# Gated attention outputs: transposed on chip in each step, stored transposed, loaded plainly

**Profiler page.** How to read it: one execution, slowest core, us unless ns; L and a number is a source line. 1 busy time by engine, 2 the same in 40 slices (tenths; PEclk the granted TensorE clock), 3 DMA queues, 4 the chain that set the end, 5 groups by cost and what they waited for, 6 DMA issues and landing times.

```text
span 1976.8 us, 32756 instructions; the slowest of 8 cores (1970.1 to 1976.8 us)
## 1 busy us (share of the span) xinstructions
PE 1926.1 (97%) x9157; PEld 875.8 (44%) x9343; DVE 1035.8 (52%) x1812; ACT 850.1 (43%) x1334; POOL 582.9 (29%) x835
## 2 busy tenths in 40 slices
PE   7999999999999999998999999999999999999997
PEld 3444444444444444444444444444444444444443
DVE  2567787777876777763222464032651306622245
ACT  3566765666667666742333113423034240232312
POOL 3322232222322364452460012900027200246001
PEclk9999999999999999999999999999999999999998
DMA  9956573557644464499941577222873208751133
GB/s 153 174 163 176 171 197 109 133 155 215 199 143 137 124 185 130 145 216 211 215 139 52 118 223 166 91 86 55 244 197 101 86 1 223 227 146 44 43 94 120
DMA packets 205787, 287.02 MB, mean 145 GB/s; under 512 B 111808, under 2 KB 150976, under 8 KB 203392
## 3 DMA queue, kind: packets, MB, share of 16 engines
q1 hardware_dynamic: 201712, 263.53, 48.1%
q0 software_dynamic: 3904, 21.40, 6.8%
HBM read 220.03 MB, written 60.82 MB: 142 GB/s over the span
## 4 chain that ended last, share of the span: by engine, by line
PE 91%; DMA 3%; issue 2%; DVE 2%; ACT 1%; SPq 1%; another core or an unknown queue 1%; POOL 0%; DVEq 0%; ACTq 0%; POOLq 0%
PE r L911 11%; PE r L807 11%; PE r L690 10%; PE r L783 10%; PE r L946 9%; PE o L911 6%; PE r L890 5%; PE o L946 5%; PE psc L911 3%; PE o L890 3%; PE pt L911 3%; PE r L857 2%; PE o L837 2%; PE pt L946 2%; PE psc L946 2%
## 5 line engine op out<-in xcount | busy, mean ns | idle before, releaser
L807 PE MATMUL r<-wts,mem 128*128 128x512 bf16 x1002 | 243.3, 382 | 7.5 <-DMA cols<-bfc 4.6
L619 POOL TENSOR_SCALAR lnc<-lnc 128x1 f32<-128x1 f32 x64 | 14.1, 221 | 768.7 <-DVE lnc L1363 626.0
L783 PE MATMUL r<-wts,mem 128*128 128x512 bf16 x980 | 233.9, 379 | 0.9
L911 PE MATMUL r<-mem,wts 128*128 128x512 bf16 x1004 | 229.9, 379 | 1.9 <-ACT wts L1101 0.9
L690 PE MATMUL r<-mem,wts 128*128 128x512 bf16 x988 | 226.1, 379 | 4.2 <-ACT mem L1041 1.9
L946 PE MATMUL r<-mem 128*128 128x512 bf16 x721 | 215.6, 379 | 1.4 <-DMA mem<-wpj_s 0.6
L1324 DVE TENSOR_TENSOR mem<-wts,mem 128x512 bf16<-128x512 bf16 x192 | 84.5, 458 | 247.4 <-ACT mem L1101 202.4
L601 POOL TENSOR_SCALAR cols<-cols 128x1 f32<-128x1 f32 x128 | 29.4, 230 | 521.8 <-ACT mem L1050 521.6
L1262 DVE SCALAR_TENSOR_TENSOR mem<-mem,cols,r 128x512 bf16<-128x512 bf16 x224 | 157.2, 743 | 31.0 <-PE r L857 29.5
L1095 ACT ACTIVATE mem<-mem,lnc 128x1024 f32<-128x1024 f32 (+1 forms) x33 | 40.0, 1214 | 299.0 <-POOL lnc L625 299.0
L570 POOL TENSOR_SCALAR mem<-mem,cols 128x128 bf16<-128x128 bf16 x240 | 145.7, 619 | 51.7 <-DVE mem L1152 40.2
(11 more groups left out here) (142 smaller groups left out, 3157.1 us busy)
## 6 DMA issues: line engine op xcount, KB each, us to landing
mem<-wpj_s SPq DMA_DIRECT2D x108, 512.0 KB, 4.6
mem<-WfcT SPq DMA_DIRECT2D x64, 512.0 KB, 5.2
mem<-WpjT SPq DMA_DIRECT2D x64, 512.0 KB, 5.1
og_s<-mem SPq DMA_DIRECT2D x128, 128.0 KB, 5.5
mem<-xin SPq DMA_DIRECT2D x32, 512.0 KB, 7.3
wts<-wo_s SPq DMA_DIRECT2D x32, 512.0 KB, 8.8
y<-mem SPq DMA_DIRECT2D x31, 512.0 KB, 4.0
mem<-Wo SPq DMA_DIRECT2D x16, 512.0 KB, 5.9
```

The costliest lines, as they stand in the source:

```text
L783: mm = e.matmul(out=R[0][:], lhsT=x0[:, k * 512 + c * 128:k * 512 + (c + 1) * 128], rhs=wv[:, h * 4096 + k * 512:h * 4096 + (k + 1) * 512] ...
L807: mm = e.matmul(out=R[1][:], lhsT=x0[:, k * 512 + c * 128:k * 512 + (c + 1) * 128], rhs=wg[:, h * 4096 + k * 512:h * 4096 + (k + 1) * 512] ...
L911: mm = e.matmul(out=bank[o % 4][:], lhsT=wfc[:, k * 4096 + o * 128:k * 4096 + (o + 1) * 128], rhs=x1T[t % 2][:, k * 512:(k + 1) * 512], st ...
```

**Starting point.**

- median of 3 runs: 1978.4 us (1976.86 to 1979.56)
- the profiled execution, its time: 1978.32 us
- its span in the profile (slowest core; cores 1970.1 to 1976.8): 1976.8 us
- TensorE (PE) busy: 1926.1 us, 97%
- VectorE (DVE) busy: 1035.8 us, 52%
- ScalarE (ACT) busy: 850.1 us, 43%
- GpSimd (POOL) busy: 582.9 us, 29%
- chain of work that ended last: PE 91%, DMA 3%, issue 2%, DVE 2%
- DMA moved: 287.02 MB, mean 145 GB/s
- first and last store of a gated output: issued at 48.4 and 914.4 us

**Computes.**

```python
o = gla_chunked(q, k, v, gk)                  # per head, 512 values per token
g = (h @ Wg).reshape(B, L, NH, HDV)
rms = o * rsqrt(mean(o * o, axis=-1) + EPS)
o = rms * g_norm_w * (g * sigmoid(g))         # the gated output, 2048 values per token
x = layernorm(x + o.reshape(B, L, 2048) @ Wo) # the output projection contracts over these 2048
...
h = gelu(qat_lora_linear(x, W_fc, ...)); x = layernorm(x + qat_lora_linear(h, W_proj, ...))
```

**Modification.**

`og_s` is laid out with the 2048 values on 128 partitions. In each attention step a DMA on the SP queue transposes the gated output from its buffer into one of two new buffers (`ogt`) on the chip, and signals `so`. One step later the SP queue waits for that transpose and stores the result to `og_s`, signalling `st0` or `st1`; a transpose waits until the store two steps before it has landed. `load_og` becomes a plain DMA, and waits for the stores by `st`.

```diff
@@ -32,7 +32,7 @@
 
 SEMS = """
 const nbl kfcl mskl wg1 wg2 wg2c lorl lorb xta0 xta1 xt0 xt1 wq0 wk0 wqk1 wqk2 wqk3 wv0 wv1 wv2 wv3 wg_0 wg_1 wg_2 wg_3
-ql0 ql1 ql2 ql3 qs0 qs1 qs2 qs3 qc0 qc1 so0 so1 so2 so3 sc_dma wo_l0 wo_l1 bpj_l wpl
+ql0 ql1 ql2 ql3 qs0 qs1 qs2 qs3 qc0 qc1 so0 so1 so2 so3 st0 st1 sc_dma wo_l0 wo_l1 bpj_l wpl
 wf0 wf1 wf2 wf3 wf4 wf5 wf6 wf7 oga_0 oga_1 oga_2 oga_3 ogb_0 ogb_1 ogb_2 ogb_3 xd0 xd1 xd2 xd3
 x_00 x_01 x_02 x_03 x_10 x_11 x_12 x_13 x_20 x_21 x_22 x_23
 ys_00 ys_01 ys_02 ys_03 ys_10 ys_11 ys_12 ys_13 ys_20 ys_21 ys_22 ys_23
@@ -217,7 +217,7 @@
     wo_s = scratch("wo_s", [128, 16384])
     wfc_s = scratch("wfc_s", [128, 32768])
     wpj_s = scratch("wpj_s", [128, 57344])
-    og_s = scratch("og_s", [NTOK, 2 * D])
+    og_s = scratch("og_s", [128, NT * 8192])
 
     xv = w["xin"].rearrange("(n p) c -> p n c", p=128)
     yv = yout.rearrange("(n p) c -> p n c", p=128)
@@ -262,6 +262,7 @@
         qb = [mem[:, a:a + 1024] for a in (41984, 43008, 55296, 56320)]
         cb = [mem[:, a:a + 1536] for a in (51200, 57344)]
         cx = [mem[:, a:a + 1024] for a in (58880, 59904)]
+        ogt = [mem[:, 52736:53248], mem[:, 60928:61440]]
         lor = mem[:, 44032:49152]
         wgk2, t1a, msk0 = mem[:, 49152:50176], mem[:, 50176:50688], mem[:, 50688:51200]
 
@@ -359,9 +360,9 @@
                 e.dma_start(out=dst, in_=qb[slot]).then_inc(s["qs%d" % slot], 16)
 
             def load_og(t, j):
-                e.dma_start_transpose(out=og2[t % 2][:, j * 2048:(j + 1) * 2048].rearrange("p (k n) -> p k n", n=128),
-                                      in_=og_s[t * 512 + j * 128:t * 512 + (j + 1) * 128, :]
-                                      ).then_inc(s["og%s_%d" % ("ab"[t % 2], j)], 16)
+                a = t * 8192 + j * 2048
+                e.dma_start(out=og2[t % 2][:, j * 2048:(j + 1) * 2048], in_=og_s[:, a:a + 2048]
+                            ).then_inc(s["og%s_%d" % ("ab"[t % 2], j)], 16)
 
             def load_x1t(t, j):
                 e.wait_ge(s["ac_xb"], 4 * t + j + 1)
@@ -387,6 +388,12 @@
                 c0, c1 = (0, 1024) if dh is None else (dh * 512, (dh + 1) * 512)
                 e.dma_start(out=yv[:, 4 * t + j, c0:c1], in_=xr[t % 3][:, j * 1024 + c0:j * 1024 + c1]
                             ).then_inc(s["ys_%d%d" % (t % 3, j)], 16)
+
+            def store_ogt(z):
+                t, c, h = tch(z)
+                a = t * 8192 + c * 2048 + h * 512
+                e.wait_ge(s["so%d" % (z % 4)], 16 * (z // 4 + 1))
+                e.dma_start(out=og_s[:, a:a + 512], in_=ogt[z % 2]).then_inc(s["st%d" % (z % 2)], 16)
 
             for g in range(NS + 2):
                 if g == 8:
@@ -416,10 +423,13 @@
                     e.dma_start(out=lor[96:112, 4096:5120], in_=lor[32:48, 4096:5120]).then_inc(s["lorb"], 16)
                 if g >= 2:
                     z = g - 2
-                    t, c, h = tch(z)
+                    if z >= 1:
+                        store_ogt(z - 1)
                     e.wait_ge(s["ve_og"], z + 1)
-                    e.dma_start(out=og_s[t * 512 + c * 128:t * 512 + (c + 1) * 128, h * 512:(h + 1) * 512],
-                                in_=og[z % 4]).then_inc(s["so%d" % (z % 4)], 16)
+                    if z >= 2:
+                        e.wait_ge(s["st%d" % (z % 2)], 16 * (z // 2))
+                    e.dma_start_transpose(out=ogt[z % 2].rearrange("p (k n) -> p k n", n=128),
+                                          in_=og[z % 4]).then_inc(s["so%d" % (z % 4)], 16)
                 if 118 <= g < 126:
                     i = g - 118
                     if i == 0:
@@ -437,17 +447,18 @@
                 if 119 <= g < 127 and g % 2 == 1:
                     j = (g - 119) // 2
                     e.wait_ge(s["ve_q"], 128)
-                    for i in range(4):
-                        e.wait_ge(s["so%d" % i], 16 * 4)
+                    for i in range(2):
+                        e.wait_ge(s["st%d" % i], 16 * 8)
                     load_og(0, j)
+            store_ogt(NS - 1)
             e.wait_ge(s["pe_o"], NS)
             e.wait_ge(s["gp_ks"], nst(NS - 1))
             load_x(0, 1)
             load_x(0, 3)
             e.wait_ge(s["pe_kv"], 2 * nst(NS - 1))
             e.wait_ge(s["ve_og"], NS)
-            for i in range(4):
-                e.wait_ge(s["so%d" % i], 16 * 32)
+            for i in range(2):
+                e.wait_ge(s["st%d" % i], 16 * 64)
             load_og(1, 0)
             load_og(1, 1)
             e.wait_ge(s["pe_g"], NS)
```

**Effect.** The kernel now needs 1.3% more time.

| | before | after |
|---|---|---|
| median of all four runs | 1979.0 us | 2006.1 us |
| the three runs that the ratio takes | 1976.9 to 1979.6 us | 2001.4 to 2006.4 us |
| ratio after / before, 95% interval | | 1.0133 [1.0108, 1.0157] |
| profiled execution, its time | 1978.32 us | 2005.83 us |
| its span on the slowest core (all cores) | 1976.8 us (1970.1 to 1976.8) | 2004.3 us (1996.0 to 2004.3) |

One run of each kernel fell in a slower state of the chip (2217.3 and 2296.5 us), and the ratio leaves it out.

What follows compares the result with a forecast made beforehand. The prediction took TensorE to bound the kernel where the change acts; minus 3.3, minus about 1 of 1.8, plus 0 to 1 us for scattered delays gave about minus 4 us, 1974 us, between 1970 and 1994.

Steps and rivals of the forecast that it cites:

- The DMA engines are half to two thirds busy in most of the attention stage, so the added work should hide.: Attention stage: the transpose and store added in each of 128 steps should hide beside the DMA traffic.
- the term of 0 to 1 us for scattered delays: Allowance in the forecast's sum for scattered delays: plus 0 to 1 us.
- The estimate of 1.7 to 2 us for a transpose of 128x512: Added on-chip transpose in each attention step: 1.7 to 2 us, estimated from 3.3 us for 128x1024 and 6.8 for 128x2048.
- The gain at the seam: Between attention and output projection: TensorE's waits for weights and last state update shorten, minus 3.3 and about 1 us.
- The other wait, for the last state update: Seam between attention and output projection: of TensorE's 1.8 us wait for this update, about 1 us would be won.
- The plain loads of the later tiles: The 28 later transposing loads become plain too; they released no wait of TensorE, so nothing was counted.
- The way to the slower side: SP queue: stores wait for transposes, weights leave late, 0.4 us in half of 128 steps, 25 us; chance of slower 0.30.

**Why the prediction was wrong.**

The forecast was about 4 us faster, 1974 us in a range of 1970 to 1994; the kernel became about 26 us slower, 2006.1 us.

**The main cause.** The loss comes from the on-chip transposes of the first two attention steps. They are issued at 48.7 and 72.6 us, while the weight loads of the GpSimd queue keep the DMA engines full, and land 23.4 and 29.5 us later; the plain stores which they replace landed in 9.1 and 11.5 us. The second one left about 13.5 us after its input was ready, because ahead of it in the SP queue stood the store of the first result, which waited for the first transpose. Four steps later the output buffers are wanted again, and ScalarE, VectorE and TensorE stand still in turn, TensorE for 24.1 us; then it ran 2.75 us behind at a granted clock of 0.50 (1.2 GHz). With only the first 16 of the 128 steps transposed on chip the kernel was 1.0115 [1.0099, 1.0131] times as long as before, against 1.0133 for the whole change; with only those 16 left without a transpose (stored as they are, so that their outputs are not the right ones) it was 1.0016 [1.0005, 1.0027].

**Why they are slow there.** On the median of the eight cores steps 4 to 12 took 56.2 us before and 79.4 us after. With a plain copy of the same bytes in 1 KB pieces in place of the early transposes they took 64.6 us, with one in 256-byte pieces 78.4 us. So of the 23.2 us about 8.4 go to a further transfer with its wait in the chain, about 13.8 to the small pieces, and about 1 to the transposing itself, which is within the scatter of the cores (78.6 to 81.2 us with the transposes, 78.1 to 79.4 us with the 256-byte copies). Each of the two kernels with copies ran once. The DMA traffic of the stretch says how the pieces cost:

```profile
q0 software_dynamic: 1687, 9.54, 81.6%
```

This is the GpSimd queue (q0, the weights and one token tile) in the changed kernel between 40 and 110 us: 1687 pieces, 9.54 MB, 81.6% of 16 engines' time. From that I estimate that one of its pieces holds an engine for 0.816 x 70 us x 16 / 1687 = 0.54 us. The transpose has about 500 pieces, some 32 for each engine, the copy in 1 KB pieces 8; the first landed in 23.4 us, the second in 9.4 us, that is by estimate 0.58 us for each piece more, about the time of one weight piece. The Trainium skill, "DMA: Bandwidth & Descriptors", section "Queues, rings and completion order", says that each DMA engine takes the queues in turn and moves a group of descriptors from one before it goes on to the next. The traces agree that a transfer with more pieces waits through more of the other queue's traffic (9.4 us with some 8 pieces for an engine, 23.4 and 23.8 us with some 32); whether a turn is one piece or a group, no run here tells apart.

**"The DMA engines are half to two thirds busy in most of the attention stage, so the added work should hide."** This is the step that failed. It holds for the stretch that it describes: from 200 to 800 us the DMA share rose from 0.56 to 0.69 and steps 12 to 119 took 747.7 us before and 747.6 us after. But the same row of busy tenths begins with two nines, the first 99 us, and the first stores leave at 48.4 us. The average was read where the exception decided. In the sum this is the term of 0 to 1 us for scattered delays: it came to one delay of about 25 us, 2.1 us of it in steps 0 to 4 and 23.2 us in steps 4 to 12 on the median core. The two stretches also differ in whose traffic it is. From 200 to 800 us most of it was in the queue of the SP transfers (q1), and the GpSimd queue (q0), which had 81.6% from 40 to 110 us, had 4.9%; no run separates this from the share itself:

```profile
q1 hardware_dynamic: 89790, 100.93, 63.9%
q0 software_dynamic: 720, 5.24, 4.9%
```

**The estimate of 1.7 to 2 us for a transpose of 128x512, from 3.3 us for one of 128x1024.** The quickest took 2.4 us, the median from 200 to 800 us was 4.2 us, and the two that matter took 23.4 and 29.5 us. What the estimate left out is the other queue: the 3.3 us are the median of transposes issued between 945 and 1761 us, when the GpSimd queue moved nothing, and even these took 3.0 to 12.9 us.

**The gain at the seam, 3.3 us for the weights of the output projection and 1 us more.** It did not come: TensorE's wait for these weights was 2.8 us after, on the slowest core. The transposing loads were indeed gone from the queue, but the last load of these weights now stands in it behind on-chip transposes and their stores, and left no earlier: 1.6 us before the output projection began, where it had been 2.4 us. First the slowest core of before (L384 is the load, L890 the projection), then that of after (L385 and L901):

```profile
904.82 1.50 SPq L384 DMA_DIRECT2D wts<-wo_s  x1
...
907.22 1.89 PE L890 MATMUL r<-wts,mem 128*128 128x512 bf16 x8
```

```profile
933.27 0.56 SPq L385 DMA_DIRECT2D wts<-wo_s  x1
...
934.89 1.89 PE L901 MATMUL r<-wts,mem 128*128 128x512 bf16 x8
```

Besides, the 3.3 us were the slowest core's own. Of the eight cores before, three waited there at all, for 3.3, 1.4 and 0.4 us, so that there was little to gain on the others; after the change five waited, for 0.7 to 3.1 us. The other wait, for the last state update, was 1.4 to 1.8 us on all eight cores before and 1.4 to 1.7 us after. With the first tile stored without a transpose the median core's span was 1973.3 us, before it was 1973.7 us.

**The plain loads of the later tiles, counted as nothing.** About right: from the last attention step to the end the median core took 1062.7 us before and 1063.3 us after, within the scatter of the cores (1061.8 to 1063.8 and 1062.4 to 1066.6 us).

**The way to the slower side.** It named 2003 us, close to the 2006.1 us measured, from a delay of 0.4 us in half of the 128 steps, with VectorE waiting for late weight pieces. That a store's wait for the transpose before it holds the queue did come true, by 13.5 us at the second step; but the loss came once, through an output buffer: in the trace the lag is 27.31 us at step 12 and 27.19 us at step 119. The size was met by chance.

**What stays open.** The kernel with the first tile stored without a transpose is still 1 to 5 us slower than before, and in some runs with on-chip transposes single cores lose a few us between steps 12 and 119 (up to 756.1 us, where the kernel before needed at most 750.4 us; 4.2 us of that was a wait of TensorE for the next token tile). The time is that of the slowest of eight cores, so such scatter adds to it. What singles out a core wasn't tried, nor whether more output buffers, or a transpose issued ahead of the earlier store, would have hidden the slow landings of the first steps.

**What to carry to other kernels.**

Before a transfer is put into every step of a loop, look at the first steps by themselves: while initial weight loads fill the DMA engines, a transfer that frees a buffer can take far longer than later on (here 23.4 and 29.5 us, against a median of 4.2 us), and an average of the DMA share over the stage doesn't show it. There, count pieces, not bytes, and keep such transfers out of the stretch (with the first 16 steps stored and loaded the old way about 7 of the 26 us were left); more buffers may help too, which no run here tried. A wait on the page of the slowest core is a gain only if the other cores have it too.

**What the runs showed of the hardware.**

An on-chip transpose of 128x512 and a plain on-chip copy of the same bytes in 256-byte pieces behaved alike beside a full weight queue: 23.4 and 23.8 us to landing for the first of each; the same copy in 1 KB pieces needed 9.4 us. With the weight queue empty the transpose took 2.4 us. A standstill of TensorE of 24 us was paid beyond its length: the granted clock was 0.50 (1.2 GHz) when it began again, and work that took 3.03 us in the kernel before took 5.78 us.
